# The last pass of a graph network on one core: the one-hots' row of node numbers and the turned attention weights are read from PSUM

### What does this kernel compute?

```
hp    = einsum('nf,hfo->hno', h, w)                      # 4 heads
e     = leaky_relu(a_src[:, src] + a_dst[:, dst] + fc_b, 0.2)
e     = exp(e - segment_max(e, src)[src])
att   = e / segment_sum(e, src)[src]
out   = mean over heads of segment_sum(att * hp[:, dst, :], src) + bias
x     = layernorm(x + out)
```

### Which lines change?

Two operands of DVE in `half_sums` are now in PSUM and not in SBUF.

- `places` is a copy of the row `iota_f` in bank 7, 144 numbers. It is made once ahead of the first chunk. The one-hots are compared with it.
- `weights` is now a view of banks 0 to 3 itself. PE's transposes write each block of 128 edges with a step of 3 numbers (2 in the last chunk), so that the weights stand in the order of the tiles as they arrive, and ACT's copy and its semaphore `tiles_turned` are gone. DVE waits for PE's `tiles_turned_ps`.

```diff
+        places = ps[:, 7, 0:GW]
+        weights = ps[:, 0:HEADS, 0:MOST]
...
-                    last = nc.tensor.transpose(ps[:, c, r * P:(r + 1) * P],
+                    last = nc.tensor.transpose(ps[:, c, r:SIZES[q]:SIZES[q] // P],
                                                row_of[:, c * MOST + r * P:c * MOST + (r + 1) * P], ident[:, :])
...
-                def weights_out_of_ps(q):
-                    n, b = SIZES[q], SIZES[q] // P
-                    for c in range(HEADS):
-                        hold(act, "act", tiles_turned_ps, HEADS * q + c + 1)
-                        nc.scalar.activation(weights[:, c, 0:n].rearrange("p (q r) -> p r q", r=b),
-                                             ps[:, c, 0:n].rearrange("p (r q) -> p r q", r=b), ACT.Copy).then_inc(tiles_turned, 1)
...
-                    for wait, job in ((0, rows_out_of_ps), (5, exponentials), (7, weights_out_of_ps)):
+                    for wait, job in ((0, rows_out_of_ps), (5, exponentials)):
...
                 link(v.tensor_copy(seams[:, :], seam_i[:, :]))
+                link(v.tensor_copy(places, iota_f[:, :]))
...
-                    v.tensor_tensor(near_half[:, h, :, :], iota_f[:, :].unsqueeze(1).broadcast_to([P, G, GW]),
+                    v.tensor_tensor(near_half[:, h, :, :], places.unsqueeze(1).broadcast_to([P, G, GW]),
                                     xc_flat[:, bass.ds((j + first) * G, G)].unsqueeze(2).broadcast_to([P, G, GW]),
                                     ALU.is_equal).then_inc(onehot_ready.sem, 1)
...
-                dve.wait_ge(tiles_turned, HEADS * (q + 1))
+                dve.wait_ge(tiles_turned_ps, HEADS * (q + 1))
```

More of the change, by code:

```diff
@@ L195, in build @@
         seg_of = nodes[:, seg_at + SCAL * MOST:seg_at + (SCAL + HEADS) * MOST]
-        weights = nodes[:, seg_at + (SCAL + HEADS) * MOST:seg_at + (SCAL + 2 * HEADS) * MOST]\
-            .rearrange("p (c t) -> p c t", c=HEADS)
-        seg_at += (SCAL + 2 * HEADS) * MOST
+        seg_at += (SCAL + HEADS) * MOST
         dst_row, before_row = nodes[:, seg_at:seg_at + MOST], nodes[:, seg_at + MOST:seg_at + 2 * MOST]
@@ L373, in build @@
         rows_turned_ps, rows_turned = sem("rows_turned_ps"), sem("rows_turned")
-        tiles_turned_ps, tiles_turned = sem("tiles_turned_ps"), sem("tiles_turned")
+        tiles_turned_ps = sem("tiles_turned_ps")
         exp_asked, exp_done, alpha_made = sem("exp_asked"), sem("exp_done"), sem("alpha_made")
```

### What does the profiler show before the change?

The page is one execution under the profiler, slowest core; times in us unless marked ns, Lnnn a source line. Parts: engine busy times, 40 slices in busy tenths (PEclk is TensorE's granted clock), DMA queues, the critical chain, the costliest instruction groups (busy, mean ns, idle before and its releaser), DMA issues.

```text
span 14974.7 us, 218620 instructions
## 1 busy us (share of the span) xinstructions
PE 8996.9 (60%) x45542; PEld 5742.7 (38%) x45542; DVE 7299.2 (49%) x21322; ACT 1842.2 (12%) x1480; POOL 10378.6 (69%) x10674
## 2 busy tenths in 40 slices
PE   4655569986665665777776767776777760023225
PEld 2322223333443443444544444444445440023214
DVE  5555532323223224666666666666666661244446
ACT  4444420000000000111111111111111110000000
POOL 6666627775776775777775777775777765777772
PEclk7677669998787887777777877777777775566667
DMA  5666645554776774111111111111111111122221
GB/s 169 215 218 215 218 131 181 176 179 137 257 259 212 256 255 133 22 22 22 22 22 22 22 23 22 22 22 21 23 23 22 23 19 34 36 50 52 46 45 44
DMA packets 1184028, 1456.97 MB, mean 97 GB/s; under 512 B 415010, under 2 KB 627140, under 8 KB 1183173
## 3 DMA queue, kind: packets, MB, share of 16 engines
q10 hardware_dynamic: 565552, 1132.67, 21.6%
q0 software_dynamic: 338944, 197.81, 8.1%
q1 hardware_dynamic: 278678, 119.14, 3.5%
HBM read 1129.74 MB, written 319.05 MB: 97 GB/s over the span
## 4 chain that ended last, share of the span: by engine, by line
POOL 52%; issue 22%; PE 10%; DVE 6%; DMA 4%; DVEq 3%; ACT 1%; SPq 0%; POOLq 0%; ACTq 0%
POOL work L740 52%; PE ps L933 3%; PE ps L919 2%; PE ps L839 1%; DMA work<-tab_sp,idx 1%; DMA idx<-in_src_tile 1%; ACT nodes L1211 1%; PE ps L854 1%; DMA work<-in_x,idx 1%; DVE big L1709 1%; DVE work L1778 1%; DVEq L1635 1%; DVE work L1789 0%; PE ps L1036 0%; PE ps L953 0%
## 5 line engine op out<-in xcount | busy, mean ns | idle before, releaser
L740 POOL DMA_INDIRECT work<-tab_sp,idx x4992 | 4725.9, 947 | 1790.6 <-issue 1775.4
L933 PE MATMUL ps<-work 128*128 128x192 f32 x9984 | 2855.9, 418 | 1759.1 <-DVE work L1789 1035.7
L933 PEld LDWEIGHTS ps<-work 128*128 128x128 f32 x9984 | 1922.3, 229 | 2571.6 <-DVE work L1789 2244.1
L1789 DVE TENSOR_TENSOR work<-work,ps 128x192 f32 x4992 | 1762.6, 353 | 1628.8 <-PE ps L933 1101.0
L740 POOL DMA_INDIRECT work<-tab_att,idx x1664 | 1766.3, 1061 | 657.9 <-issue 507.0
L740 POOL DMA_INDIRECT work<-tab_gcn,idx x1664 | 1590.5, 956 | 556.5 <-issue 549.5
L854 PE MATMUL ps<-nodes,work 128*96 128x384 bf16 (+1 forms) x6664 | 1731.0, 381 | 174.5 <-DMA nodes<-counts_d 111.1
L919 PE MATMUL ps<-work,wk 128*32 128x144 f32 x10080 | 1780.3, 330 | 7.4 <-DVE work L1789 6.8
L740 POOL DMA_INDIRECT work<-in_x,idx x1248 | 1247.0, 999 | 702.5 <-issue 383.2
L1645 DVE TENSOR_TENSOR big<-big,ps 32x12 f32 (+2 forms) x3936 | 619.6, 157 | 2094.2 <-PE ps L827 1163.8
L1248 ACT ACTIVATE work<-zero 128x2496 f32<-128x2496 f32 x318 | 725.4, 2282 | 5489.0 <-PE ps L919 5482.9
(11 more groups left out here) (225 smaller groups left out, 5615.2 us busy)
## 6 DMA issues: line engine op xcount, KB each, us to landing
nodes<-counts_d ACTq DMA_DIRECT2D x468, 1056.0 KB
counts_d<-nodes ACTq DMA_DIRECT2D x104, 2376.0 KB
nodes<-counts_d ACTq DMA_DIRECT2D x144, 1320.0 KB
work<-counts_d ACTq DMA_DIRECT2D x117, 1056.0 KB
work<-tab_sp,idx POOLq DMA_INDIRECT x4992
work<-basis_d SPq DMA_DIRECT2D x312, 160.0 KB
work<-edge_rows SPq DMA_DIRECT2D x112, 320.0 KB
edge_rows<-work ACTq DMA_DIRECT2D x104, 320.0 KB, 2.4
```

The lines of the kernel that those rows point to most:

```text
L740: pool.indirect_dma_start(out=rows(p, r)[:, t, 0:ROW[p]], out_offset=None, in_=TABLE[p], in_offset=bass.IndirectOffsetOnAxis(ap=idx[:, r, ...
L933: nc.tensor.matmul(ps[:, t % SUB, 0:K12 * TW], u0[:, s % 2, t % SUB, :], vb[:, t % SUB, :, :].rearrange("p k j -> p (k j)"), start=True, s ...
L1789: v.tensor_tensor(to, to, got, ALU.add).then_inc(mom_added.sem, 1)
```

### What were the times without the change?

| what | value |
|---|---|
| time, median of 3 runs | 14964.41 us (14935.78 to 14974.39) |
| profiled execution, own time as the profile gives it (first to last instruction) | span 14974.7 us |
| PE busy | 8996.9 us (60%) |
| DVE busy | 7299.2 us (49%) |
| ACT busy | 1842.2 us (12%) |
| POOL busy | 10378.6 us (69%) |
| first gather of the last pass to the end of its last gather | about 12453 to 14726 us |
| from there to the end | about 248 us |

### What was predicted before the run?

The prediction took POOL's chain of indirect gathers, some delayed by DVE, as the bound. 14974.7 - 158.6 - 0.5 + 0 = 14815.6 us span; the median lay 10.3 us below the span before, so 14805 us, range 14768 to 14842.

### Faster or slower?

The edit saved 1.0% of the run time.

| what | before | after |
|---|---|---|
| time, median | 14959.76 us, 4 runs (14935.78 to 14974.39) | 14800.22 us, 4 runs (14796.64 to 14815.32) |
| ratio after to before | | 0.990, 95% interval 0.9885 to 0.9914 |
| span of the profiled execution | 14974.7 us | 14813.6 us |
| gathers of the last pass, summed | 1766.3 us | 1604.6 us |
| first to last gather of the pass | 2273.3 us | 2111.4 us |

Forecast were 14805 us for the median and 14815.6 for the span. The kernel is faster by 1.0%, and the interval (0.86 to 1.15%) is far from zero. In a second comparison the ratio was 0.9899 (0.9883 to 0.9916).

The account below looks back on a forecast made before the run.

Parts of the forecast that it names:

- Gathers beside the half sums, 158.6 us: Last pass: 535 gathers beside half sums lose their excess over 944 ns each, 158.6 us in all.
- The first input in PSUM: Comparison L1861 with first input in PSUM, second in SBUF, frees POOL's gathers: 147 us taken, bounds 0 and 147.
- The first rival: Comparison L1861 still holds POOL's gathers; only 12 us under L1867 and 0.5 go, time 14952 us; chance 5%.
- The split of 147 and 12 us between the lines: Gather excess counted by the DVE line they start under: about 147 us under comparison L1861, 12 under weighing L1867.
- The end of chunk 3: After SP's last indices: DVE 80.3 us, PE 77, gathers 82.5; margin about 5 us, so no gain lost.
- The second rival: End of chunk 3 becomes the bound through longer DVE instructions or stepped transposes: 14820 us; chance 7%.
- DVE's durations, nothing: After the last gather, 16 comparisons (0.2 us) and 64 weighings (-0.2 us) sum to nil; bounds 4 us either way.
- the slower rival: Weighing L1867 pauses at each change among four PSUM banks; at 2 us per weighing, time 15032 us; chance 2%.
- The turning of the weights, 0.5 us: Last chunk: without ACT's copies DVE starts its first comparison 0.5 us earlier after PE's 8 transposes.
- the step, nothing: PE's 8 last-chunk transposes writing PSUM with a step cost nothing; bounds nothing and 5.8 us.
- The tail, still 248 us: From the last gather to the end, where DVE sets the pace, the time stays 248 us.
- The range, 14768 to 14842: Forecast 14805 us with 37 us each side, from the runs' spread (29 below, 10 above), 4 us each way, 5.8 up.

Follow-up runs that it names:

- the row of numbers alone: Kernel before, with only the comparison's row of node numbers in PSUM, ACT's weight copies kept: 14809.89 us beside 14937.13, ratio 0.9914.
- weights alone: Changed kernel with the comparison reading the row of node numbers from SBUF again, weights still in PSUM: 14940.07 us beside 14937.13, ratio 1.0002.
- the last two kernels: Changed kernel plus attention scan penalties in PSUM, 14773.82 us (0.9893); that plus all-head operations done head by head in the first four chunks, 14780.57 us (0.9885).
- the four pieces: Kernel before with each comparison cut into four of 128x576, both inputs still in SBUF: 14833.64 us beside 14937.13, ratio 0.9931.
- heads apart: Changed kernel plus scan penalties in PSUM, and seven all-head attention operations done head by head in the first four chunks: 14780.57 us beside 14951.90, ratio 0.9885.

### Why was the prediction right?

*Gathers beside the half sums, 158.6 us.* Under comparisons and weighings 159 us of excess went, and 161.7 us over the whole pass. Some 2 us of that are no effect of the change: the gathers of the spline passes, which it does not touch, were 1.1 ns shorter in this execution as well (4720.2 us for 4725.9).

*The first input in PSUM.* This was the open point, with bounds of 0 and 147 us. The rows of before could not tell, since a gather that starts with L1466 or with L1861 goes through either way. The trace after and the row of numbers alone tell: in the trace after, 274 gathers overlap a comparison, with 0.1 us of excess in all, and the longest takes 0.96 us. The comparison is as long as before, so it was the place of its input and not its length that held the gathers. The first rival is dead. That length alone holds nothing could be read before the change: 28 gathers start under the four reciprocals L2001 of 9.75 us, which read one input from SBUF, and none takes more than 0.96 us. The rule of the Trainium skill, SBUF — State Buffer, "Who interferes with whom", that a DVE instruction with at most one SBUF input, outside the 2-port modes, does not contend with GpSimd, gave the right answer for the slot on which the rows were silent, and this trace agrees with it.

*The split of 147 and 12 us between the lines.* The trace before gives it so, by the gathers that start under each. As gains of the single edits it is right for the weights (11.2). For the comparison alone it was 139, since the parts are not independent; for the sum this did not matter, as both were taken away.

*The end of chunk 3.* Forecast were, from the last indices, 80.3 us for DVE's preparation and 82.5 for ACT's last half. Measured are 14570.95 - 14490.50 = 80.45 and 82.98. The second rival's bound was not reached.

*DVE's durations, nothing.* The weighing is 7 ns shorter, the comparison the same. The weighing reads four banks in one instruction at no price (677 ns), so the slower rival is dead too.

*The turning of the weights, 0.5 us, and the step, nothing.* Measured are 0.52 us less of wait, of which 0.33 is left between the last gather and the first comparison. The 8 transposes take 1.94 us in both traces. The Trainium skill, PSUM — Partial Sum Buffer, "Specifications (TRN2)", says that an access pattern that is not contiguous slows matmuls significantly; this is not borne out for these transposes of 128 columns with a step of two numbers. Nor is it for the step of three: over all 56, of which 48 have it, the median is 421 ns in both traces.

*The tail, still 248 us.* It was 244.4. Of the 4 us 0.3 are the turning, 1.3 lie between the first comparison and the node phase, and 2.6 in the node phase itself, which the change doesn't touch (0.3 are lost again behind it): 40.41 us before and 37.77 after for the same 196 products.

```profile
14898.00:14939.00 41.00, 40.41 (x196) 40.30 (x196) 5.24 (x15) 0.00 (x0) 0.00 (x0) 0.53 0.01 2
```

```profile
14739.00:14778.00 39.00, 37.77 (x196) 37.66 (x196) 5.82 (x16) 0.00 (x0) 0.00 (x0) 0.57 0.01 2
```

The last column but two is the granted clock, 0.53 and 0.57. PE, some 80% busy in the 8 us ahead of the phase, came into it at the higher level, 2.4 GHz. In the phase it works without a pause, and the clock fell to the lower level, 1.2 GHz, 1.8 us into it before the change and 4.7 us into it after. In the eight traces the clock fell either 1.5 to 2.1 us in, with a phase of 40.1 to 40.6 us (before, weights alone, and the last two kernels), or 4.1 to 4.7 us in, with 37.7 to 38.3 us (the changed kernel twice, the row alone, the four pieces). So it goes with neither of the two edits, since the last two kernels hold both; what sets it stays open, and the forecast has no term for it. On the other hand the passes ahead of the last took 4.8 us more in this execution (first gather of the pass at 12457.7 for 12452.9). Together: +4.8 - 161.9 - 4.0 = -161.1 us, the difference of the spans. So the span came within 2 us of the forecast partly by luck: 3 us more from the gathers and 3.5 more from the tail than the sum has, against 4.8 us more ahead of the pass.

*The range, 14768 to 14842.* Its 37 us to each side are more than the terms named for it add up to, 29 + 4 = 33 us below and 10 + 4 + 5.8 = 20 us above. The measured 14800.22 lies within these too.

### What carries over to other kernels?

Where POOL issues indirect gathers one after the other and they set the time, look at the spread of their durations and not at the mean alone, and lay the long ones over DVE's timeline. A DVE instruction with both inputs in SBUF can hold a gather that starts under it until its end. Put one input in PSUM, either one (147 and 12 us of delay fell to nothing here), or where that can't be, cut the instruction: pieces of 0.75 us took off 114 of 147 us, pieces of 0.56 us nearly all. Delays of this kind are not additive: what one instruction no longer holds, the next may catch, so count over all lines and not for one.

### What did the runs show of the hardware?

Whether a gather is held depends on where it starts. This is worked out from all rows of the last pass before the change. 100 gathers start while a comparison runs. 96 of them start 0.12 us or more after it, and every one ends 0.82 us after the comparison's end (0.815 to 0.834). The other 4 start within 0.01 us of it and take 0.94 us, and then it is the comparison that is longer, 2.59 us for 2.55. The gather of the last line in the earlier trace rows is one of these; this is the comparison under it, and the next gather, which is held and ends 0.82 us after it:

```profile
14561.15 2.59 DVE L1861 TENSOR_TENSOR work<-iota_f,xc 128x2304 f32<-128x2304 f32 x1
...
14562.40 2.16 POOL L740 DMA_INDIRECT work<-tab_att,idx  x1 [0.30 <-issue]
```

The weighings do the same: 35 gathers are held until 0.82 us after the end of the weighing under which they start. 37 start within 0.02 us of one and pass, and the weighing takes 0.72 us or more for 0.68. 114 start in a weighing's last 0.16 us and pass too.

The waiting so goes both ways. Beside the attention before the change, the scans L1908, one every 1.25 us and so at the pace of the gathers, held only 3 gathers, though they read two inputs from SBUF. For 44 gathers it was the scan that was longer, 0.99 to 1.03 us for 0.96 (columns as above):

```profile
13458.30 0.96 DVE L1908 TENSOR_TENSOR_SCAN nodes<-work,nodes 128x384 f32<-128x384 f32 x1
...
13459.49 1.03 DVE L1908 TENSOR_TENSOR_SCAN nodes<-work,nodes 128x384 f32<-128x384 f32 x1
13459.52 0.94 POOL L740 DMA_INDIRECT work<-tab_att,idx  x1 [0.30 <-issue]
...
13460.74 1.02 DVE L1908 TENSOR_TENSOR_SCAN nodes<-work,nodes 128x384 f32<-128x384 f32 x1
13460.77 0.94 POOL L740 DMA_INDIRECT work<-tab_att,idx  x1 [0.30 <-issue]
```

Each of these scans starts 0.03 us ahead of a gather, and the pair stays in step. The same was seen with heads apart, where a piece took 0.62 us for 0.56. A held gather has 0.82 us left of its 0.944 when DVE's instruction ends. That fits a gather which needs SBUF at one moment, by this difference some 0.12 us after its start (an estimate). Why one that starts together with DVE's instruction goes first is not shown.
